# Second cross attention: exponentials and low parts by chunks of one or two key tiles, value sums in one bank

**Trace summary.** How to read it: one execution, slowest core, us unless ns; L and a number is a source line. 1 busy time by engine, 2 the same in 40 slices (tenths; PEclk the granted TensorE clock), 3 DMA queues, 4 the chain that set the end, 5 groups by cost and what they waited for, 6 DMA issues and landing times. The chain is left out here.

```text
span 2145.1 us, 36095 instructions
## 1 busy us (share of the span) xinstructions
PE 1937.0 (90%) x12856; PEld 1194.0 (56%) x12856; DVE 1336.0 (62%) x2583; ACT 1085.6 (51%) x2139; POOL 634.5 (30%) x558
## 2 busy tenths in 40 slices
PE   7888876989999999998999999998888877899998
PEld 4555543457887788864545445454456552455553
DVE  4666565457566656675848567477889946545333
ACT  4666654234333433354726356375589993344333
POOL 3555511014333333302101001010466750223220
PEclk8999997989999999999999999999689958999999
DMA  4000003401111011115110010001700004566533
GB/s 145 26 26 2 1 1 123 144 26 50 50 49 49 25 50 49 44 47 134 40 40 22 19 42 17 1 1 39 166 3 2 3 2 150 176 190 182 122 71 94
DMA packets 101178, 129.87 MB, mean 61 GB/s; under 512 B 8312, under 2 KB 59640, under 8 KB 101008
## 3 DMA queue, kind: packets, MB, share of 16 engines
q1 hardware_dynamic: 94304, 112.10, 16.9%
q0 software_dynamic: 6720, 15.73, 3.8%
HBM read 101.73 MB, written 22.87 MB: 58 GB/s over the span
## 5 line engine op out<-in xcount | busy, mean ns | idle before, releaser
L1154 POOL TENSOR_TENSOR wl<-stage,wh 128x512 fp32r<-128x512 f32 x80 | 116.0, 1475 | 272.1 <-DVE wh L1149 272.1
L2797 POOL TENSOR_TENSOR PTl<-P,PTh 128x512 f16<-128x512 f32 (+2 forms) x160 | 148.7, 937 | 124.6 <-ACT PTh L2921 122.1
L77 PE MATMUL PS<-XTh,wh 128*128 128x512 f16 x416 | 161.1, 387 | 24.3 <-ACT t L2320 19.0
L1740 POOL TENSOR_TENSOR Zl<-z,Zh 128x512 f16<-128x512 f32 x32 | 51.1, 1598 | 427.9 <-ACT Zh L1903 427.9
L2920 ACT ACTIVATE P<-PS 128x512 f32<-128x512 f32 (+3 forms) x256 | 144.2, 563 | 46.3 <-PE PS L2865 43.2
L78 PE MATMUL PS<-XTl,wh 128*128 128x512 f16 x416 | 160.5, 386 | 0.0
L79 PE MATMUL PS<-XTh,wl 128*128 128x512 f16 x416 | 160.4, 386 | 0.0
L2921 ACT ACTIVATE PTh<-PS 128x512 f16<-128x512 f32 (+3 forms) x256 | 145.9, 570 | 0.0
L2937 DVE TENSOR_REDUCE M<-PS 128x1 f32<-128x640 f32 (+3 forms) x128 | 127.0, 1011 | 4.4 <-PE PS L2849 4.4
L1392 ACT ACTIVATE h<-PS,bup 128x512 f32<-128x512 f32 x64 | 44.0, 688 | 147.3 <-PE PS L79 146.5
L2865 PE MATMUL PS<-QS,KS 98*128 98x512 f16 (+3 forms) x256 | 101.1, 396 | 18.4 <-ACT PTh L2921 14.2
(11 more groups left out here) (379 smaller groups left out, 5948.5 us busy)
## 6 DMA issues: line engine op xcount, KB each, us to landing
stage<-in_ffn_W SPq DMA_DIRECT2D x18, 1024.0 KB, 5.3
stage<-in_ffn_Wg SPq DMA_DIRECT2D x9, 1024.0 KB, 5.3
stage<-in_ffn_Wup SPq DMA_DIRECT2D x16, 512.0 KB, 3.9
stage<-in_ffn_Wdn SPq DMA_DIRECT2D x16, 512.0 KB, 3.8
wq<-in_attn_wq SPq DMA_DIRECT2D x4, 1024.0 KB, 6.0
C<-in_ctx SPq DMA_DIRECT2D x8, 512.0 KB, 8.6
stage<-in_ffn_Wsw SPq DMA_DIRECT2D x16, 256.0 KB, 3.4
stage<-in_attn_WV SPq DMA_DIRECT2D x16, 256.0 KB, 4.3
```

The costliest lines, as they stand in the source:

```text
L77: pe.matmul(out, a[0], b[0], start=start, stop=False, skip_group_check=True)
L1154: self.c.nc.gpsimd.tensor_tensor(self.piece(self.low[q], ch), self.piece(self.stage, ch), plain(self.piece(self.high[q], ch)), ALU.subtrac ...
L2797: ops.tensor_tensor(PTl[:, (CT * n + kt) % RING, cols], P32[:, (CT * n + kt) % SLOTS, cols], PTh[:, (CT * n + kt) % RING, cols], ALU.subtr ...
```

**Old kernel.**

| what | value |
| --- | --- |
| time, median of 3 | 2146.45 us (2143.15 to 2147.96) |
| the profiled execution's own time | 2146.88 us |
| its span | 2145.1 us, granted clock 0.946 |
| busy in the span: PE, VectorE, ScalarE, GpSimd | 1937.0, 1336.0, 1085.6, 634.5 us |
| first and last start of the 16-bit exponentials of this stage | 1519.3 and 1755.1 us |
| exponentials of this stage | 256 of 32 bits, 256 of 16 bits |

**Reference program.**

```python
HEADS = 16
qh = q.reshape(B, Sq, HEADS, hd).transpose(0, 2, 1, 3)
...
scores = jnp.einsum('bhqd,bhkd->bhqk', qh, kh) / math.sqrt(hd)
qi = jnp.arange(Sq)[:, None] + (Sk - Sq)
ki = jnp.arange(Sk)[None, :]
causal = ki <= qi
scores = jnp.where(causal[None, None], scores, jnp.asarray(MASKED_BIAS, scores.dtype))
attn = jax.nn.softmax(scores, axis=-1)
out = jnp.einsum('bhqk,bhkd->bhqd', attn, vh)
```

**Change tried.** Key tiles are taken in five chunks a head, of one tile or two; even and odd heads split them differently, so that chunks of two banks (banks 4 and 5) and of one bank (bank 6) take turns. An exponential, in either form, and a low part cover a whole chunk: 10 exponentials a head in place of 16, five low parts in place of eight. GpSimd makes the low parts of chunks 0, 3 and 4, VectorE of 1 and 2. PTh and PTl hold two whole heads, P32 three chunks. The value sums of successive heads, and the turned maxima, share bank 7, so the first value tile of a head waits for the output of the head before (`need(pe, z_out, n)`), and the output stands first in VectorE's round. The turning of the maxima moves from behind tile 5 to behind tile 1, and `value_tile` runs at other places (VALUES_AT).

```diff
-    SLOTS = 6
-    RING = CT + 5
+    SLOTS = 3
     ZW = DV + 1
-    ON_POOL = (0, 2, 4, 6, 7)
+    CHUNKS = [[(0, 1), (2,), (3, 4), (5,), (6, 7)], [(0,), (1, 2), (3,), (4, 5), (6, 7)]]
+    NCH = len(CHUNKS[0])
+    VALUES_AT = [(), (), (0, 1), (2,), (3,), (4,), (5,), (6, 7)]
+    ON_POOL = (0, 3, 4)
+    WIDTHS = [S - max(kt - K0, 0) * P for kt in range(CT)]
+    FIRST = [sum(WIDTHS[:kt]) for kt in range(CT)]
...
-        P32 = sb("P32", [P, SLOTS, S], F32)
+        P32 = sb("P32", [P, SLOTS, 2 * S], F32)
...
-        PTh, PTl = sb("PTh", [P, RING, S], F16), sb("PTl", [P, RING, S], F16)
+        PTh, PTl = sb("PTh", [P, 2, sum(WIDTHS)], F16), sb("PTl", [P, 2, sum(WIDTHS)], F16)
...
+        def chunk_banks(i):
+
+            return c.PS[:, 4:6, :].rearrange("p a b -> p (a b)") if i % 2 == 0 else c.PS[:, 6, :]
...
-            return c.PS[:, 6 + n % 2, 0:QT * ZW].rearrange("p (q e) -> p q e", q=QT)
-
-        def turned_bank(n):
-
-            return c.PS[0:GS * QT, 6 + n % 2, QT * ZW:QT * ZW + P]
+            return c.PS[:, 7, n % 2 * QT * ZW:(n % 2 + 1) * QT * ZW].rearrange("p (q e) -> p q e", q=QT)
+
+        turned_bank = c.PS[0:GS * QT, 7, 2 * QT * ZW:2 * QT * ZW + P]
...
-        def low_part(engine, ops, n, kt, done):
-            cols = slice(first_query(kt), S)
-            engine.wait_ge(exp_done, CT * n + kt + 1)
-            ops.tensor_tensor(PTl[:, (CT * n + kt) % RING, cols], P32[:, (CT * n + kt) % SLOTS, cols], PTh[:, (CT * n + kt) % RING, cols],
-                                 ALU.subtract).then_inc(done, 1)
+        def low_part(engine, ops, i, done):
+            cols = columns(i)
+            engine.wait_ge(exp_done, i + 1)
+            ops.tensor_tensor(PTl[:, i // NCH % 2, cols], P32[:, i % SLOTS, 0:cols.stop - cols.start],
+                              PTh[:, i // NCH % 2, cols], ALU.subtract).then_inc(done, 1)
...
-                    for kt in ON_POOL:
-                        low_part(pool, nc.gpsimd, n, kt, lo_pool)
+                    for j in ON_POOL:
+                        low_part(pool, nc.gpsimd, NCH * n + j, lo_pool)
...
-                need(pe, exp_done, i - 1)
+                if first:
+                    need(pe, exp_done, i - 1)
                 q0 = first_query(kt)
-                bank = c.PS[:, 4 + i % 2, :]
-                last = pe.matmul(bank[:, q0:S], KS[g][0:R + 2, h, kt * P:(kt + 1) * P], QS[g][0:R + 2, h, q0:S],
+                at = FIRST[kt] - columns(i).start
+                out = chunk_banks(i)[:, at:at + WIDTHS[kt]]
+                last = pe.matmul(out, KS[g][0:R + 2, h, kt * P:(kt + 1) * P], QS[g][0:R + 2, h, q0:S],
                                  start=True, stop=(kt < K0), skip_group_check=True)
                 if kt >= K0:
-                    last = pe.matmul(bank[:, q0:q0 + P], c.identb[:], triT[:], start=False, stop=True,
+                    last = pe.matmul(out[:, 0:P], c.identb[:], triT[:], start=False, stop=True,
                                      skip_group_check=True)
-                last.then_inc(e_done, 1)
+                if final:
+                    last.then_inc(e_done, 1)
...
-                wait_lo(pe, n, kt)
+                i, first, _ = chunk_of(n, kt)
+                if first:
+                    wait_lo(pe, i)
                 if kt == 0:
                     if n % H == 0:
                         pe.wait_ge(cross.values_in[b], 32)
-                    need(pe, z_out, n - 1)
-                    pe.wait_ge(m_shift, 1 + sum(turn_group(i) is not None for i in range(n + 1)))
-                hi, lo, slot = Vh[b][:, kt, h, :], Vl[b][:, kt, h * DV:(h + 1) * DV], (CT * n + kt) % RING
+                    need(pe, z_out, n)
+                    pe.wait_ge(m_shift, 1 + sum(turn_group(i) is not None for i in range(n + 2)))
...
-                    if n >= 1:
-                        value_tile(n - 1, kt)
-                    if kt == 5 and turn_group(n) is not None:
+                    if kt == 1 and turn_group(n) is not None:
                         turn_maxima(turn_group(n), n)
+                    for k in VALUES_AT[kt] if n >= 1 else ():
+                        value_tile(n - 1, k)
...
-                for kt in range(CT):
-                    i = CT * n + kt
-                    cols = slice(first_query(kt), S)
+                for j, kts in enumerate(CHUNKS[n % 2]):
+                    i = NCH * n + j
+                    cols = columns(i)
+                    width = cols.stop - cols.start
                     act.wait_ge(e_done, i + 1)
                     if i >= SLOTS:
-                        wait_lo(act, *divmod(i - SLOTS, CT))
-                    need(act, z_done, i + 1 - RING)
-                    nc.scalar.activation(P32[:, i % SLOTS, cols], c.PS[:, 4 + i % 2, cols], ACT.Exp, scale=SC)
-                    nc.scalar.activation(PTh[:, i % RING, cols], c.PS[:, 4 + i % 2, cols], ACT.Exp,
+                        wait_lo(act, i - SLOTS)
+                    need(act, z_done, CT * (n - 2) + kts[-1] + 1)
+                    nc.scalar.activation(P32[:, i % SLOTS, 0:width], chunk_banks(i)[:, 0:width], ACT.Exp, scale=SC)
+                    nc.scalar.activation(PTh[:, n % 2, cols], chunk_banks(i)[:, 0:width], ACT.Exp,
                                          scale=SC).then_inc(exp_done, 1)
...
-                    if n < N and kt not in ON_POOL:
-                        low_part(dve, nc.vector, n, kt, lo_dve)
+                    if n < N and kt in (3, 5):
+                        low_part(dve, nc.vector, NCH * n + kt // 2, lo_dve)
                     if kt % 2 == 1 and n + LEAD < N:
                         max_tile(n + LEAD, kt // 2)
-                    if kt == 2 and n >= 2:
+                    if kt == 0 and n >= 2:
                         output(n - 2)
-                    if kt == 6 and turn_group(n) is not None:
+                    if kt == 1 and turn_group(n) is not None:
                         shift_parts(turn_group(n), n)
```

More of the change, by code:

```diff
@@ L2771, in head, with chunk_of, wait_lo, columns @@
             return b, i // GS + 4 * (i % GS), n // GS, i % GS
[L2773 to L2777, removed]
+        def chunk_of(n, kt):
+            for j, kts in enumerate(CHUNKS[n % 2]):
+                if kt in kts:
+                    return NCH * n + j, kt == kts[0], kt == kts[-1]
+        def wait_lo(engine, i):
+            n, j = divmod(i, NCH)
+            if j in ON_POOL:
+                engine.wait_ge(lo_pool, len(ON_POOL) * n + ON_POOL.index(j) + 1)
+            else:
+                engine.wait_ge(lo_dve, (NCH - len(ON_POOL)) * n + j)
+        def columns(i):
+            n, j = divmod(i, NCH)
+            kts = CHUNKS[n % 2][j]
+            return slice(FIRST[kts[0]], FIRST[kts[-1]] + WIDTHS[kts[-1]])
+        def chunk_banks(i):
+            return c.PS[:, 4:6, :].rearrange("p a b -> p (a b)") if i % 2 == 0 else c.PS[:, 6, :]
         def first_query(kt):
@@ L2854, in turn_maxima @@
                 need(pe, z_out, n - 1)
-                pe.transpose(turned_bank(n), M[:, g].rearrange("p j q -> p (j q)"), c.ident[:]).then_inc(m_turned, 1)
+                pe.transpose(turned_bank, M[:, g].rearrange("p j q -> p (j q)"), c.ident[:]).then_inc(m_turned, 1)
             def exp_tile(n, kt):
                 _, _, g, h = head(n)
-                i = CT * n + kt
+                i, first, final = chunk_of(n, kt)
                 if kt == 0 and n % GS == 0:
                     pe.wait_ge(m_in, 32 * (n // GS + 1))
-                need(pe, exp_done, i - 1)
+                if first:
+                    need(pe, exp_done, i - 1)
                 q0 = first_query(kt)
-                bank = c.PS[:, 4 + i % 2, :]
-                last = pe.matmul(bank[:, q0:S], KS[g][0:R + 2, h, kt * P:(kt + 1) * P], QS[g][0:R + 2, h, q0:S],
+                at = FIRST[kt] - columns(i).start
+                out = chunk_banks(i)[:, at:at + WIDTHS[kt]]
+                last = pe.matmul(out, KS[g][0:R + 2, h, kt * P:(kt + 1) * P], QS[g][0:R + 2, h, q0:S],
                                  start=True, stop=(kt < K0), skip_group_check=True)
                 if kt >= K0:
-                    last = pe.matmul(bank[:, q0:q0 + P], c.identb[:], triT[:], start=False, stop=True,
+                    last = pe.matmul(out[:, 0:P], c.identb[:], triT[:], start=False, stop=True,
                                      skip_group_check=True)
-                last.then_inc(e_done, 1)
+                if final:
+                    last.then_inc(e_done, 1)
             def value_tile(n, kt):
                 b, h, _, _ = head(n)
-                wait_lo(pe, n, kt)
+                i, first, _ = chunk_of(n, kt)
+                if first:
+                    wait_lo(pe, i)
                 if kt == 0:
@@ L2877, in value_tile @@
                         pe.wait_ge(cross.values_in[b], 32)
-                    need(pe, z_out, n - 1)
-                    pe.wait_ge(m_shift, 1 + sum(turn_group(i) is not None for i in range(n + 1)))
```

(15 more changed lines are left out.)

**After the run.** The kernel now needs 0.64% more time.

The changed kernel takes 2160.19 us (median of 5, 2154.81 to 2162.76) where the kernel before takes 2146.45 us: 13.7 us more, ratio 1.0064 with a 95% interval of 1.0044 to 1.0083.

The account below looks back on a forecast made before the run. VectorE was taken to set the pace, with a longer loop added: about 7.7 us for 7.2 over some 20 heads, plus 10 us, less 2 to 4 us in the last heads, giving 2153 us, range 2137 to 2166 us.

Parts of the forecast that it names:

- The sum: Heads past the stage's start: about 7.7 us for 7.2 over some 20 heads, plus 10 us, before the last heads' gain.
- The wait for the output: First value tiles wait for the previous head's output, which VectorE does after its last two maxima (1.08 and 1.21 us).
- What makes an even head long: Loop between low parts of tiles 3 and 4 in successive heads, through maxima, output, values, score 4, exponentials: about 8.0 us.
- The shift now also holds the value tiles: Value tiles, in the changed kernel, would newly wait for the shift too: 0.3 us a head.
- 7.2 us a head before: Steady state of the kernel before: 178 exponentials, 16 a head, in 80 us, so a head takes about 7.2 us.
- The last heads give back 2 to 4 us: Last heads, which have no maxima: cheaper exponentials were to give back 2 to 4 us.
- Cheaper exponentials: ScalarE: six exponentials a head removed, fixed part some 0.04 us each, saving about 0.25 us a head.
- The strongest way to the other side: TensorE and ScalarE run far enough ahead; VectorE never waits for the wide exponential, its 6.8 us is the head: about 2136 us.

**Why the prediction was right in its direction, and where it missed.**

**Main cause.** Value sums of successive heads and the turned maxima share one PSUM bank, so TensorE's first value products wait for VectorE's output of the head before (and, once in four heads, for the shift, which VectorE makes of the turned maxima), and the scores behind them wait too. With value sums given two banks (the maxima's scores squeezed into one bank each to make room, which also took away the wait for the shift) and the chunks left as they are, the kernel took 2152.04 us, 1.0015 of before in place of 1.0064; with the shared bank and the new places of value tiles, output, turning and shift put into the kernel before, without chunks, it took 2168.22 us, 1.0090. I said slower and 2153 us, with a range up to 2166 us; it is 2160.19 us, so the rise of 13.7 us is twice the 6.6 us forecast.

**The sum: partly luck.** I added 10 us for the heads with maxima. Between the starts of two outputs (VectorE's division of a head's value sums) lies the time of a head. From output 4 to output 24 the changed kernel's trace lost 11.1 us, but 3.6 us of it in the 14 heads to output 18, about half of my 0.5 us a head, and 7.5 us in the six after them, four of which have a cost that I had left out (the norm's statistics, below). For the last heads I took off 2 to 4 us, and they lost 5 us.

**The wait for the output: right.** I had the first value tiles wait until VectorE had done two more maxima and the output. In the trace they start 0.10 us after the output ends, and TensorE's idle time ahead of value products (weight loads and products added up) rises from 20 to 56 us. I forecast 8.0 us for even heads and 6.8 us for odd ones; plain heads, those without the shift, mostly measured 8.3 and 6.48 us.

**What makes an even head long: half right.** I drew one loop, from output to values to scores 3 and 4 (those of key tiles 3 and 4, a wide chunk in even heads) to their exponential to VectorE's low part. With the output put ahead of the last maximum, even heads fell only to 7.95 us, and with two value banks they stayed at 7.96 us. There TensorE's score 3 waits until ScalarE has emptied the wide chunk (0, 1), and score 4 comes 0.46 us too late for ScalarE, as the timeline with two value banks has it:

```profile
1613.51 0.39 PE L2886 MATMUL PS<-QS,KS 98*128 98x512 f16 x1 [0.88 <-ACT PTh L2947]
...
1614.90 1.02 ACT L2946 ACTIVATE P<-PS 128x1024 f32<-128x1024 f32 x1 [0.46 <-PE PS L2889]
```

So the output's wait is worth only some 0.35 us in a plain even head; it costs more in heads with the shift and the statistics.

**"The shift now also holds the value tiles", 0.3 us a head: misread.** It held them in the kernel before already: their products waited for its first step 6.6 us in six times there, and 2.8 us in seven with the change. What is new is that the turning of the maxima on TensorE, which comes ahead of the shift, waits for the output: 8.6 us in seven times, where the kernel before records no such wait.

**7.2 us a head before: a mis-sized term.** It came from 80 us of trace. Over the outputs 4 to 18 a head took 7.42 us before (6.93 us, and 8.26 us with the shift) and 7.68 us after: 3.6 us lost in 14 heads, where my 0.5 us a head would be 7 us. The 7.7 us for the head after the change was right; the 7.2 us for the head before was too low.

**The norm's statistics: left out.** In four heads VectorE takes batch statistics of the first outputs, 0.9 us each, and with the change they stand ahead of an output for which TensorE waits. These heads took 9.09, 8.14, 10.53 and 8.06 us, and the six outputs 18 to 24 lost 7.5 us. With the output moved ahead of the statistics and of the last maximum the four took 7.95, 6.67, 10.51 and 6.67 us.

**The last heads give back 2 to 4 us: this step failed.** They cost 5 us: the outputs 24 to 31 span 48.4 us for 43.3. The granted clock there is 0.50, TensorE's lower level of 1.2 GHz, in both kernels: in the changed one it is 1.00 up to 1728 us and 0.50 from 1732 us, after TensorE has begun its last maximum's scores at 1724 us. The changed kernel's timeline in an even head without maxima:

```profile
1758.18 0.60 ACT L2946 ACTIVATE P<-PS 128x512 f32<-128x512 f32 x1
...
1758.35 0.61 PE L2886 MATMUL PS<-QS,KS 98*128 98x512 f16 x1 [0.91 <-ACT PTh L2947]
...
1759.14 0.59 PE L2886 MATMUL PS<-QS,KS 98*128 98x512 f16 x1
...
1759.88 1.02 ACT L2946 ACTIVATE P<-PS 128x1024 f32<-128x1024 f32 x1 [0.60 <-PE PS L2889]
```

TensorE may write score 3 only when ScalarE has finished the wide chunk before last (0.91 us idle), and score 4 is not there when ScalarE has done the narrow chunk in between (0.60 us idle). With single tiles ScalarE's only gap was 0.3 to 0.4 us a head of 7.03 us, as in the kernel before:

```profile
1734.59 0.60 ACT L2920 ACTIVATE P<-PS 128x512 f32<-128x512 f32 x1 [0.32 <-PE PS L2865]
```

This is mostly the chunks' own cost: with two value banks the stretch still takes 47.5 us, and with the shared bank and single tiles 45.2 us. That it alone makes up the 0.15% that two value banks leave is read from these stretches, not shown by a run of its own.

**Cheaper exponentials: the size was right, the use was not.** An exponential of 1,024 columns starts 0.92 us ahead of the next one, two of 512 take 0.96 us, so about 0.04 us is saved for each that goes, as estimated. But ScalarE waits for scores in the end, and nothing of the saving shows in the time: even without the shared bank the kernel took 1.0015 of before.

**The strongest way to the other side**, VectorE never waiting and the time near 2136 us, did not come near: no kernel run here was faster than before.

**What to carry to other kernels.**

Before two users of a double-buffered bank are put into one, look where the reader of the first stands in its engine's order: everything ahead of it, maxima and statistics that no one waited for, joins the wait. Fewer and wider instructions on an engine that waits for its input gave nothing here; and where wide and narrow buffers take turns, as here, compare the narrow one's work with the time to refill the wide one, at the lowest clock that the trace shows. Before one engine's instruction is cut into pieces, look who waits for the last piece. A wait that a view puts down to one engine should be checked against the end of every other instruction that the waiter needs.

**What the hardware showed that was not expected.**

VectorE's low part of 512 columns takes 0.68 us at 1611.98 us, but 1.78 us at 1617.95 us, beside one of 1,024 columns on GpSimd (VectorE's and GpSimd's timelines of the changed kernel):

```profile
1611.98 0.68 DVE L2816 TENSOR_TENSOR PTl<-P,PTh 128x512 f16<-128x512 f32 x1
...
1617.95 1.78 DVE L2816 TENSOR_TENSOR PTl<-P,PTh 128x512 f16<-128x512 f32 x1 [1.24 <-ACT PTh L2947]
...
1617.06 2.13 POOL L2816 TENSOR_TENSOR PTl<-P,PTh 128x1024 f16<-128x1024 f32 x1
```

It ends at 1619.73 us, 0.54 us after GpSimd's instruction has ended at 1619.19 us, as if it had stood still until then. The Trainium skill's page "SBUF — State Buffer", section "SBUF: two separate sides", says that a VectorE operation with two SBUF inputs and a GpSimd operation that reads SBUF take turns at a shared port, each for its whole instruction. This trace agrees (1.78 us for 0.68). With the change GpSimd's widest low part went from 512 to 1,024 columns, and the average of VectorE's 512-column form rose from 736 to 968 ns (1560 to 1700 us). With two value banks and GpSimd's low parts in pieces of at most 256 columns it fell to 730 ns, but the kernel got slower, 1.0048 of before for 1.0015 with them whole, as ScalarE then waited 12.4 us for the pieces. What the hold on VectorE costs in time thus stays open.
